# Cross-attention scores of 12 of 16 batches as float32r products over high and low parts that a DMA spreads over 32 rows

### What is the reference?

```python
q = (Q @ W_q.T).reshape(B, -1, 16, 8).transpose(0, 2, 1, 3)
k = (K @ W_k.T).reshape(B, -1, 16, 8).transpose(0, 2, 1, 3)
v = (V @ W_v.T).reshape(B, -1, 16, 8).transpose(0, 2, 1, 3)
scores = jnp.einsum('bhqd,bhkd->bhqk', q, k) / np.sqrt(8)
e = jnp.exp(jnp.clip(scores, -50.0, 50.0))
attn = e / jnp.sum(e, axis=-1, keepdims=True)
out = jnp.einsum('bhqk,bhkd->bhqd', attn, v)     # then heads joined, @ W_o.T
```

### What was edited?

Batches 0 to 3 stay as they were. For the others the weights of keys and queries are laid out so that the four heads of a block interleave. ScalarE writes a projection rounded to float32r (the high part), VectorE subtracts that from the PSUM bank (the low part), and both are stored to memory. Four loads a group of keys (four batches) or a pair of queries bring them back, so that each block of 32 rows holds for a head its 8 features four times: rows high, high, low, low of the keys against high, low, high, low of the queries. One float32r product over these 32 rows gives the sum of all four. The masked copies for batches 4 to 15 are gone; the query projection of pair 3 moves from the first pair's turn into the second's. The diff (left out: declarations, renamed waits and one wait of ScalarE for the mask that goes):

```diff
...
@@ -79,9 +84,18 @@
         wsum, mw, wsc = (sb(n, [128, 3]) for n in ("wsum", "mw", "wsc"))

         ctxs = x1T[:, :, :].rearrange("p (c b) t -> p c (b t)", c=4)
-        KT = sb("KT", [128, B, T])
-        KM = sb("KM", [128, 4, B, T])
-        QT = sb("QT", [128, 3, 2, T])
+        KT = sb("KT", [128, 4, T])
+        KM = sb("KM", [128, 4, 4, T])
+        QT = sb("QT", [128, 2, 2, T])
+        Qs = sb("Qs", [128, 3, SLOT])
+        Ks = sb("Ks", [128, 3, 2 * SLOT])
+
+        def KHL(c):
+
+            if c == 3:
+                return P2x[:, :, :].rearrange("p (a b) t -> p a (b t)", a=2)
+            return X2[:, 8 * c - 8:8 * c, :].rearrange("p (a b) t -> p a (b t)", a=2)
+
         Vc = sb("Vc", [128, B, D])
         vx = sb("vx", [128, 2, 2, H * 32 + 16])
         Eb = Tz[:, :, :, :].rearrange("p c r d -> p c (r d)")
...
@@ -161,6 +178,19 @@
             "sc_ready hm_ready ht_done hq_ready dn_done s3_ready")
         var3, rstd3, y_ready = sems("var3 rstd3 y_ready")
         out_dma = [sem(f"out_dma{i}") for i in range(2)]
+
+        def store_part(dram, tile, i, part, ready, count, done):
+
+            nc.sync.wait_ge(ready, count)
+            w = tile.shape[-1]
+            nc.sync.dma_start(bass.AP(dram.tensor, 256 * w * i + 4 * w * part, [[8 * w, 32], [w, 4], [1, w]]),
+                              tile[:, part, :]).then_inc(done, 16)
+
+        def load_rows(tile, dram, i, row, part, done):
+
+            w = tile.shape[-1] // 4
+            nc.sync.dma_start(tile[row::4, :], bass.AP(dram.tensor, 256 * w * i + 4 * w * part, [[8 * w, 32], [1, 4 * w]])
+                              ).then_inc(done, 16)

         def store_kernel(eng, c):

@@ -196,6 +226,22 @@
             sp.dma_start(xp[:, :, :], xprm).then_inc(ld_xp, 16)
             sp.dma_start(mk8[:, :], mask).then_inc(ld_mask, 16)

+            for c in range(1, 4):
+                store_part(keys, KHL(c), c - 1, 0, k_ready, c + 1, kst_dma[c - 1])
+                store_part(keys, KHL(c), c - 1, 1, k_split, c, kst_dma[c - 1])
+            for c in range(1, 4):
+                sp.wait_ge(kst_dma[c - 1], 32)
+                for row in range(4):
+                    load_rows(Ks[:, c - 1, :], keys, c - 1, row, row // 2, kld_dma[c - 1])
+            for n in range(2, PAIRS):
+                store_part(queries, QHL[:, n % 2, :, :], n, 0, q_hi, n - 1, qst_dma[n % 3])
+                store_part(queries, QHL[:, n % 2, :, :], n, 1, q_split, n - 1, qst_dma[n % 3])
+                sp.wait_ge(qst_dma[n % 3], 32 * ((n + 1) // 3))
+                if n >= 5:
+                    sp.wait_ge(scored, 2 * n - 4)
+                for row in range(4):
+                    load_rows(Qs[:, n % 3, :], queries, n, row, row % 2, qld_dma[n % 3])
+
             for n in range(PAIRS):
                 sp.wait_ge(y_ready, 2 * n + 2)
                 sp.dma_start(out[:, 2 * n:2 * n + 2, :], yo[:, n % 2, :, :]).then_inc(out_dma[n % 2], 16)
@@ -334,12 +380,11 @@
             def keys_evac(c):
                 act.wait_ge(k_proj, c + 1)
                 keys = PB[c % 2][:, :].rearrange("p (b t) -> p b t", b=4)
-                if c < 2:
-                    a.activation(KT[:, 4 * c:4 * c + 4, :], keys, ACT.Copy).then_inc(k_ready, 1)
+                if c == 0:
+                    a.activation(KT[:, :, :], keys, ACT.Copy).then_inc(k_ready, 1)
                 else:
-                    for m in range(4):
-                        ins = a.activation(KM[:, m, 4 * c:4 * c + 4, :], keys, ACT.Copy, scale=rowmask[:, m:m + 1])
-                    ins.then_inc(k_ready, 1)
+                    act.wait_ge(k_done, 1)
+                    a.activation(KHL(c)[:, 0, :].bitcast(f32r), PB[c % 2][:, :], ACT.Copy).then_inc(k_ready, 1)
                 act.wait_ge(v_proj, c + 1)
                 a.activation(Vc[:, 4 * c:4 * c + 4, :], PB[3 - c % 2][:, :].rearrange("p (b d) -> p b d", b=4),
                              ACT.Copy).then_inc(vc_ready, 1)
...
@@ -377,10 +421,13 @@

             def query_evac(n):
                 act.wait_ge(q_proj, n + 1)
-                if n >= 3:
-                    act.wait_ge(scored, 2 * n - 4)
-                a.activation(QT[:, n % 3, :, :], query_bank(n).rearrange("p (b t) -> p b t", b=2),
-                             ACT.Copy).then_inc(q_ready, 1)
+                if n < 2:
+                    a.activation(QT[:, n, :, :], query_bank(n).rearrange("p (b t) -> p b t", b=2),
+                                 ACT.Copy).then_inc(q_ready, 1)
+                else:
+                    if n >= 4:
+                        act.wait_ge(qst_dma[(n - 2) % 3], 32 * ((n - 1) // 3))
+                    a.activation(QHL[:, n % 2, 0, :].bitcast(f32r), query_bank(n), ACT.Copy).then_inc(q_hi, 1)

             def exp_batch(b):
                 act.wait_ge(scored, b + 1)
@@ -437,6 +484,7 @@
             for n in range(PAIRS - 1):
                 exp_batch(2 * n + 1)
                 if n == 1:
+                    query_evac(3)
                     x1T_evac(4)
                 os_evac(n, 0)
                 if n == 0:
@@ -446,7 +494,7 @@
                     x1T_evac(3)
                     query_evac(2)
                 os_evac(n, 1)
-                if n + 3 < PAIRS:
+                if 1 <= n < PAIRS - 3:
                     query_evac(n + 3)
                 if n >= 1:
                     ot_evac(n - 1)
@@ -573,15 +621,21 @@
             dve.wait_ge(z_ready, 4)
             for q in range(3):
                 v.tensor_copy(U[L * q:L * q + L, 1, :, :], U[L * q + L:L * q + 2 * L, 0, :, :]).then_inc(u_dve, 1)
+
+            def keys_low(c):
+                dve.wait_ge(k_ready, c + 1)
+                v.tensor_tensor(KHL(c)[:, 1, :].bitcast(f32r), PB[c % 2][:, :], KHL(c)[:, 0, :], ALU.subtract).then_inc(k_split, 1)
+
+            keys_low(1)
             dve.wait_ge(ld_f, 16)
             v.tensor_reduce(wsum[:, :], Wf[:, :, :], AX.X, ALU.add, apply_absolute_value=True).then_inc(wsum_ready, 1)
             dve.wait_ge(ld_rmask, 16)
-            for c in range(2):
-                dve.wait_ge(k_ready, c + 1)
-                for m in range(4):
-                    ins = v.tensor_scalar(KM[:, m, 4 * c:4 * c + 4, :], KT[:, 4 * c:4 * c + 4, :],
-                                          rowmask[:, m:m + 1], None, ALU.mult)
-                ins.then_inc(km_ready, 1)
+            dve.wait_ge(k_ready, 1)
+            for m in range(4):
+                ins = v.tensor_scalar(KM[:, m, :, :], KT[:, :, :], rowmask[:, m:m + 1], None, ALU.mult)
+            ins.then_inc(km_ready, 1)
+            keys_low(2)
+            keys_low(3)

             dve.wait_ge(wsum_done, 1)
             v.tensor_scalar(mw[:, :], PB[3][:, 0:3], 1.0 / (D * INNER), QMIN, ALU.mult, ALU.max).then_inc(mw_ready, 1)
@@ -628,6 +682,13 @@

                 dve.wait_ge(exped, u // 2 + 1)
                 v.tensor_scalar(Eb[:, u % 4, :], Eb[:, u % 4, :], E50, EM50, ALU.min, ALU.max).then_inc(clipped, 1)
+
+            def queries_low(n):
+                dve.wait_ge(q_hi, n - 1)
+                if n >= 4:
+                    dve.wait_ge(ot_ready, n - 3)
+                v.tensor_tensor(QHL[:, n % 2, 1, :].bitcast(f32r), query_bank(n), QHL[:, n % 2, 0, :],
+                                ALU.subtract).then_inc(q_split, 1)

             def normalise(n):
                 dve.wait_ge(c1_done, n + 1)
@@ -711,6 +772,8 @@
                 if n >= 2:
                     residual(n - 2)
                 clip_half(4 * n + 2)
+                if n == 1:
+                    queries_low(3)
                 if n >= 1:
                     normalise(n - 1)
                 clip_half(4 * n + 3)
@@ -719,6 +782,10 @@
                     x2_max(n - 2)
                 clip_half(4 * n + 4)
                 clip_half(4 * n + 5)
+                if n == 0:
+                    queries_low(2)
+                if 1 <= n < PAIRS - 3:
+                    queries_low(n + 3)
             need(mark(v.tensor_scalar(mdn[:, :], mw[:, 2:3], 1.0 / 127.0, None, ALU.mult)))
             mark(v.tensor_scalar(odmin[:, :], mdn[:, :], QMIN, None, ALU.mult))
             scales(0, EARLY)
...
@@ -870,23 +937,36 @@
                     pe.wait_ge(s1_ready, 2)
                 elif n == 2:
                     pe.wait_ge(s1_ready, 5)
-                if n != 0:
+                if n in (1, 2):
                     pe.wait_ge(q_ready, n)
+                elif n >= 3:
+                    pe.wait_ge(q_split, n - 2)
                 if n >= 5:
                     pe.wait_ge(ot_ready, n - 4)
                 mm(query_bank(n), Wq, x1T[:, 2 * n:2 * n + 2, :].rearrange("p b t -> p (b t)")).then_inc(q_proj, 1)

             def score(b):
-                pe.wait_ge(q_ready, b // 2 + 1)
+                n = b // 2
+                if b < 4:
+                    pe.wait_ge(q_ready, n + 1)
                 if b >= 1:
                     pe.wait_ge(exped, b)
                 if b == 0:
-                    pe.wait_ge(km_ready, 2)
```

(45 more changed lines are left out.)

### What did one profiled run look like?

One profiled execution on the slowest core, in us unless ns is written; L12 is line 12 of the kernel. 1 busy time (PEld: TensorE's weight loads), 2 busy tenths in 40 slices (PEclk: granted clock), 3 DMA queues, 4 the chain that ended last, 5 costly groups with the idle time before them and its releaser, 6 DMA issues.

```text
span 157.4 us, 4839 instructions
## 1 busy us (share of the span) xinstructions
PE 105.1 (67%) x1898; PEld 79.9 (51%) x1898; DVE 124.3 (79%) x366; ACT 103.1 (66%) x180; POOL 78.2 (50%) x122
## 2 busy tenths in 40 slices
PE   0042984995567887999999897674292965557430
PEld 0042752985545666778777685543071643443320
DVE  6999999918999425698897989699768599999731
ACT  3894399900549865866868656782674789999610
POOL 8689995086672020162442522042424457777752
PEclk9999997799999999999999999999959699999955
DMA  2791289700000000000000000000000100010000
GB/s 93 243 341 50 52 329 364 282 4 0 0 0 4 4 2 4 4 0 4 2 4 4 0 4 4 0 0 4 0 0 2 35 0 33 33 37 33 33 33 33
DMA packets 3583, 8.18 MB, mean 52 GB/s; under 512 B 645, under 2 KB 1798, under 8 KB 3434
## 3 DMA queue, kind: packets, MB, share of 16 engines
q1 hardware_dynamic: 3386, 7.07, 12.6%
q10 hardware_dynamic: 176, 0.82, 1.5%
HBM read 6.75 MB, written 1.13 MB: 50 GB/s over the span
## 4 chain that ended last, share of the span: by engine, by line
PE 39%; DVE 24%; ACT 20%; issue 10%; POOL 4%; DVEq 0%; ACTq 0%; POOLq 0%
PE PB L796 17%; PE PA L796 14%; ACT Tz L390 7%; PE PB L1011 4%; DVE st L517 3%; DVE U L693 2%; DVE U L648 2%; DVE sm L743 2%; ACT U L351 2%; DVE Tz L630 2%; ACT X L326 2%; ACT U L473 2%; PE PB L943 2%; DVE U L756 2%; ACT x L331 2%
## 5 line engine op out<-in xcount | busy, mean ns | idle before, releaser
L390 ACT ACTIVATE Tz<-PA 128x2048 f32<-128x2048 f32 x16 | 30.0, 1876 | 13.1 <-PE PA L796 13.1
L630 DVE TENSOR_SCALAR Tz<-Tz 128x1024 f32<-128x1024 f32 x32 | 21.5, 698 | 8.6 <-ACT Tz L390 8.6
L796 PE MATMUL PA<-QT,KM 32*128 32x128 f32 x512 | 18.8, 282 | 4.0 <-ACT QT L382 1.7
L796 PEld LDWEIGHTS PA<-QT,KM 32*128 32x128 f32 x512 | 15.9, 186 | 8.0 <-issue 7.2
L254 POOL COPY vx<-Vc 128x128 f32<-128x128 f32 x16 | 8.8, 551 | 18.9 <-PE PB L796 18.2
L277 POOL TENSOR_SCALAR ve<-mv 128x2 f32<-128x2 f32 x8 | 4.0, 496 | 28.0 <-DVE mv L520 28.0
L796 PE MATMUL PB<-Tz,vx 128*32 128x128 f32 x512 | 17.5, 276 | 0.1
L796 PEld LDWEIGHTS PB<-Tz,vx 128*32 128x32 f32 x512 | 12.9, 109 | 3.1 <-issue 1.5
L796 PE MATMUL PB<-x1T,Ws 128*128 128x256 f32 (+1 forms) x24 | 11.4, 560 | 4.1 <-ACT Vc L344 2.5
L331 ACT ACTIVATE x<-x,nb,rs 128x128 f32<-128x128 f32 x16 | 7.1, 522 | 10.0 <-POOL nb L274 10.0
L943 PE MATMUL PB<-Ws,U 128*128 128x128 f32 x16 | 3.6, 312 | 14.4 <-DVE U L684 14.4
(11 more groups left out here) (109 smaller groups left out, 266.8 us busy)
## 6 DMA issues: line engine op xcount, KB each, us to landing
Tz<-kpad SPq DMA_DIRECT2D x1, 2048.0 KB, 10.1
x<-xrev SPq DMA_DIRECT2D x4, 256.0 KB, 4.7
x1T<-ctxT SPq DMA_DIRECT2D x2, 512.0 KB, 7.7
xp<-xprm SPq DMA_DIRECT2D x1, 1024.0 KB, 12.2
out<-U SPq DMA_DIRECT2D x8, 128.0 KB, 1.9
Wf<-wfn ACTq DMA_DIRECT2D x1, 768.0 KB, 4.7
Ws<-heads_w SPq DMA_DIRECT2D x1, 384.0 KB, 6.8
rowsB<-rows SPq DMA_DIRECT2D x1, 192.0 KB, 6.2
```

What stands on the lines that cost most here:

```text
L390: a.activation(Eb[:, h:h + 2, :].rearrange("p u k -> p (u k)"), PA[:, :], ACT.Exp, scale=float(DH) ** -0.5).then_inc(exped, 1)
L630: v.tensor_scalar(Eb[:, u % 4, :], Eb[:, u % 4, :], E50, EM50, ALU.min, ALU.max).then_inc(clipped, 1)
L796: return t.matmul(o, l, r, start=start, stop=stop)
```

### How fast was the old version?

| | |
|---|---|
| time, median of 2 (lowest to highest) | 159.64 us (159.3 to 159.97) |
| the profiled execution: time, span | 159.2 us, 157.4 us |
| busy over the span: PE, DVE, ACT, POOL | 105.1, 124.3, 103.1, 78.2 us |
| busy from 80 to 90 us: PE, DVE, ACT, POOL | 9.55, 8.82, 7.13, 4.44 us of 10 |
| busy from 90 to 100 us: PE, DVE, ACT, POOL | 7.36, 8.29, 6.02, 2.67 us of 10 |
| mean granted TensorE clock of the profiled execution | 0.94 |
| chain that ended last: PE, DVE, ACT, issue, POOL | 39%, 24%, 20%, 10%, 4% |

### What was predicted before the run?

The prediction took VectorE, close behind TensorE in the attention, to bound each pair at about 6.3 us; 159.6 us less 2 for shorter pairs plus 1 for the first round trip gave about 158.5 us, range 156.3 to 161.6.

### Did it help?

The edit cost 2.1% of the run time.

The changed kernel takes 162.97 us (median of 11, 160.95 to 165.58) against 159.21 us (median of 10) before: ratio 1.0214, 95% interval 1.0162 to 1.0267. It is slower by about 2%, and the forecast of 158.5 us with 156.3 to 161.6 us missed. The execution that was profiled first took 166.0 us, more than any of these, so the rows come from a second profile of the same kernel (160.96 us, span 159.2 us) unless another is named. Ratios leave out executions more than 1.5% slower than the fastest of their kernel, medians hold all; where the two say different things, both are given.

A forecast was written before the change was run, and what follows sets the result against it.

The forecast's parts named there:

- The steady part: Attention, batches 4 to 15: VectorE's new subtraction limits the gain; period from 6.6 to about 6.3 us, about 2 us gained.
- the size of the round trip: First pair through memory: subtraction till about 56.5 us, a store, four loads, the last landing near 62 us.
- the move of the third projection: Attention: third projection moves behind the scores of batch 3, which start sooner; the first spread pair's scores still some 1.5 us late.
- The sum: Whole kernel: 159.6 us, less 2 us in the attention's pairs, plus 1 us at the first spread pair: about 158.5 us.
- the 0.6 us that the prediction took off the loss: First spread pair: shorter time of its scores, 0.6 us, set against their coming some 1.5 us late.
- the forecast loss: First pair through memory: scores come some 1.5 us late, less 0.6 us of their shorter time: 1 us back.
- No wait for the later queries: Attention, pairs after the first spread one: queries have two to three batch times, keys over 20 us, so no wait.

### Why was the prediction wrong?

**Main cause: the round trip through memory of the first pair whose queries are spread that way.** The kernel took 162.97 us for 159.21 where 158.5 were forecast. The round trip makes TensorE wait 3.61 us before the scores of batch 4, and TensorE then runs at 1.2 GHz through the next batch. From the 4th to the 6th exponential 12.47 us pass for 7.50 before the change. With that pair's four loads reading other rows that were stored long before, so that this wait alone goes and batches 4 and 5 are scored on other data, the kernel took 160.74 us for 164.05 (the fastest executions 157.84 and 160.96). With the round trip alone put into the kernel before, that took 163.76 us for 159.23.

**The steady part: the size was right, the reason is not borne out.** The prediction said that VectorE stands close behind and needs 6.2 us a pair with the new subtraction, so that faster scores shorten a pair only from 6.6 to about 6.3 us and give 2 us in all. Measured are 0.67 us for 1.17 us of scores (0.6 forecast), 6.35 us a pair, and 1.9 us from the 6th exponential to the last. But VectorE was busy 5.86 us of such a pair (5.63 before, where the prediction had 5.8), and behind the 0.41 us of the subtraction it waits 0.27 us for TensorE. From the end of TensorE's weighing and query projection to the residual 1.49 us pass for 1.79 before, though the scores between them are 0.5 us shorter: ScalarE's two copies now end last there, and TensorE waits 0.15 us for the second. That the period came out is so in part luck. A pair without the subtraction took 5.74 us, but it has no query projection either, and no run took the subtraction out alone. The last batch gained nothing: from the exponential of batch 13 to that of batch 15 8.02 us pass for 8.05.

**Wrong: the size of the round trip.** The prediction took the last load to land near 62 us, 6.85 us after the queries leave PSUM. They left at 55.29 us and the scores started at 63.25 us, 7.96 us later. The subtraction ended at 56.58 us, as forecast; but the pieces behind it were longer than forecast, which was 1.9 us (an output store) for each transfer and so some 1.7 us for the four issues: the second store counted as landed 2.1 us after its issue, the four loads were issued one by one in 2.40 us from 58.70 us, and a load landed 2.5 us after its own issue. That is 1 us more. The Trainium skill says on the page "DMA: Bandwidth & Descriptors", section "Latency and other measured facts", that the receipt from memory is most of a transfer's fixed cost of about 2 us; the 2.1 us for 128 KB are of that size; no run here splits them.

**Right, but worth nothing: the move of the third projection.** As forecast it brought the scores of batch 3 forward (55.06 us for 56.36), and TensorE was ready for batch 4 at 59.64 us instead of 60.60. This only made the wait longer, as the data came when they came.

**Left out: the clock behind a wait.** The sum had no term for it. Within the wait the granted clock fell to 0.50 (1.2 GHz), and it stayed there from 62 to 68 us. The scores of batch 4 then took 1.12 us, not 0.67, so the 0.6 us that the prediction took off the loss were not there, and the next exponential came 4.34 us later. With products put into the wait the granted clock from 60 to 70 us was 1.00 instead of 0.66 and that distance 2.65 us: 1.7 us are the clock. The Trainium skill, page "TensorE: Matmul & The Clock Gate", section "What's actually happening", puts it as "the default state is throttled, and activity releases the throttle"; the profiles with and without those products agree.

**The sum again.** At the first spread pair the forecast loss was 1 us. By the exponential of batch 5 it was 3.6 us (68.76 us for 65.03, less 0.14 us of a later start): 1.0 us more of round trip, 0.6 us of shorter scores that did not come, 1.1 us of slow products behind (4.34 us for 3.26 before). With the steady part's 1.9 us the attention is 1.7 us longer (55.20 us for 53.49 from the first exponential to the last), where 1 us was to be gained.

**Beyond the attention.** The sum had no term there. The faster scores of batch 15 leave TensorE idle for 2.52 us instead of 1.70 at the end of the attention, since the scales come from a chain on VectorE that no score shortens; in the changed kernel the clock is at 1.2 GHz behind it, and the way from the last exponential to the second bfloat16 copy for the feed-forward takes 9.27 us for 8.00. With products put into this wait it took 8.00 us again; the kernel took 161.77 us, ratio 1.017, which is not clear of the changed kernel's 1.0214. In the profiles the loss does not reach the end: 57.8 us from the last exponential to the end before, 57.8 in the changed kernel, 57.9 with the products.

**The other pairs.** "No wait for the later queries" held in the changed kernel only because its first wait put them ahead. With that wait gone, the next pair's scores waited 1.04 us. The round trip is a chain of its own on the transfer queue: two stores, a landing, four issues, and then the next pair. With the key traffic moved and the second wait filled as well, the stores of one pair landed 6.3 us after those of the pair before (start at 64.43 and 70.75 us, 2.3 us to landing), about as long as a pair of batches takes, and the scores of batch 14 waited 1.87 us.

**Still open.** The median lost 3.8 us, the attention 1.7 us in the profile of the execution of 160.96 us and 2.8 us in the one of 166.0 us. In the faster one the attention is the whole difference (span 159.2 us for 157.4). The rest lies in stretches that change from execution to execution: from the last exponential to the end 57.8 and 60.8 us in these two, with more of it at 1.2 GHz in the longer one. A stop of up to 1.93 us inside the convolution appears in four of six profiles with the key traffic and in neither of two with that traffic moved later, but with that move alone the kernel took 163.56 us, ratio 1.0147 (1.0056 to 1.0237), not clear of the changed kernel's. With both waits treated, batches 4 and 5 again on other data, and the key traffic moved, the kernel took 157.65 us for 159.64, ratio 0.9714.

### What carries over to other kernels?

A detour through memory is a chain: store, landing, issue of each load, landing. Add these up one by one from rows, compare them with the time until the first use and not only with that of the steady state, and let the first items that can't wait go the old way or leave earlier. The Trainium skill says the last of these among its "Rules for kernel authors" ("DMA: Bandwidth & Descriptors"): issue early, compute, wait late; with the first loads issued early, though of other rows, the median fell by 3.3 us here. And count a wait of TensorE with the slow products behind it, and look for the places where shorter products only make an old wait longer.

### What did the hardware show beyond that?

- Sixteen float32r products of 32x128 by 128 columns took 0.67 us in 16 records, the float32 ones 1.17 us in 32: less than twice as fast.
- Four loads of 128 KB on one queue are issued in 2.40 us, 0.6 us each, and twelve loads of 256 KB in 8.10 us, 0.67 us each; the count of transfers more than their bytes made that part of the round trip.
- The convolution's 256 products stopped at the 178th in every profile that had a stop, for 0.31 to 1.93 us, with no wait that the profile names; the cause is open.
